# Keys packed as 64 + 13 for the transposes and attention products of a cross-attention and feed-forward block

### What is the reference?

```python
x = x + attention(layernorm(x), ctx)          # x: 2 x 2048 x 512, ctx: 2 x 77 x 512, 16 heads of 32
#   q = xn @ Wq.T + bq ; k = ctx @ Wk.T + bk ; v = ctx @ Wv.T + bv
#   softmax(q k^T / sqrt(32)) v, heads joined, @ Wo.T + bo
x = x + ffn(layernorm(x))                     # 512 -> 1408 -> 512
#   xq = quant(xn)   (one scale from the largest |xn| of the whole tensor)
#   h = quant(silu(xq @ Wgate_q.T) * (xq @ Wup_q.T))   (again one scale for all of h)
#   h @ Wdown_q.T    (weights quantized by row)
```

### Which lines change?

Eight heads form an octet. Their 8 x 77 probabilities are stored as 8 x 64 leading keys side by side, and the 8 x 13 last keys go into a zero-padded tile, `tails`, of eight strips of 16. An octet is then five chunks of 128 columns, each transposed into one bank and copied as 128 x 512 by ScalarE or (chunks 1, 3 and 6) by VectorE. The attention products of an octet are two over the tails (64 rows, 128 columns) and eight over 64 leading keys. v is stored to match, in both 64-row halves with the 13 last rows in the strips, moved there once by ten DMAs; its columns and the rows of Wo are permuted on input. The bn_stats of the x two tiles ahead stand singly behind the neg_max of each sub-block, no longer together behind the first attention step. The order of the second half of a tile is new and the same for all engines. The scores of sub-block 0 are now adjacent. `dev` has one buffer instead of two, except for the last two tiles; `bo_b` and the context's buffer lie in `wdT`, which makes the first turn into `wdT` wait for the last `res_bias`.

```diff
+SPLIT = 64
+TAIL = 16
+SPARED = TAIL - (KEYS - SPLIT)
+OCTETS = HEADS // (2 * GH)
+CHUNKS = GH + 1
+SECOND_HALF = [("Q", 0), ("T", 0), ("T", 1), ("T", 2), ("T", 3), ("Q", 1), ("T", 4), ("Q", 2), ("A", 0),
+               ("Q", 3), ("T", 5), ("T", 6), ("T", 7), ("T", 8), ("T", 9), ("O", 0), ("A", 1)]
+COPY1 = (1, 3, 6)
+LN2_AT = {("T", 3): "M", ("T", 4): "01", ("Q", 2): "23", ("A", 0): "R"}
...
+            def octet(t, k, o):
...
+                for a in range(2):
+                    ins = pool.tensor_tensor(
+                        tails[:, k, o, a * SPLIT:(a + 1) * SPLIT].rearrange("p (c n) -> p c n", n=TAIL)[:, :, SPARED:],
+                        raw[:, a::2, SPLIT:], heads[:, a::2].unsqueeze(2).to_broadcast([P, GH, KEYS - SPLIT]), ALU.mult)
+                done(ins, "tails")
+                after(pool, "tails", t, nth_half(t, k, o))
+                rows = pr[:, k, o * width:o * width + 2 * GH * SPLIT].rearrange("p (h n) -> p h n", n=SPLIT)
+                done(pool.tensor_tensor(rows, raw[:, :, 0:SPLIT], heads.unsqueeze(2).to_broadcast([P, 2 * GH, SPLIT]),
+                                        ALU.mult), "probs")
...
+            def pT_copy0(t, n):
+                after(act, "pT", t, n)
+
+                if n >= CHUNKS:
+                    after(act, "attn", t, 1)
                 else:
                     after(act, "attn", t - 1)
...
+                done(act.activation(pT[:, n % CHUNKS, :], t_bank(n), ACT.Copy), "pT_copy0")
...
             def abs_dev(t, par, k):
...
+                elif k:
+                    after(act, "ln2_max", t, k - 1)
...
-                        if s[1] == 1 and not first:
-                            w_whole(t, 0)
-                        if s[1] == 2:
-                            w_whole(t, 1)
+                    if s == ("Q", 1) and not first:
+                        w_whole(t, 0)
+                    if s == ("T", 8):
+                        w_whole(t, 1)
                     if s[0] == "A":
-                        o_lead(t, s[1])
+                        o_lead(t, 2 * s[1])
+                        o_lead(t, 2 * s[1] + 1)
...
+                    if nth2 is not None:
+                        ln1_stats(t + 2, par, nth2, k)
                     inv_sum(t, k, 0)
...
+                    if s == ("T", 3) and nth2 is not None:
+                        ln1_mean(t + 2)
...
-                    if s == ("A", 0) and nth2 is not None:
-                        ln1(t + 2, par, nth2)
...
+            def p_T(t, n):
...
+                for k in range(SUBS):
+                    if c < GH:
+                        first = o * 2 * GH * KEYS + c * P
+                        src = pr[:, k, first:first + P]
                     else:
+                        src = tails[:, k, o, :]
+                    m = pe.transpose(t_bank(n)[:, k * P:(k + 1) * P], src, ident[:, :])
+                done(m, "pT")
+
+            def attn(t, par, o):
+
+                for n in range(o * CHUNKS, (o + 1) * CHUNKS):
+                    after(pe, *copy_of(n)[:1], t, copy_of(n)[1])
+                if o:
+                    after(pe, "o_trail", t, 1)
                 else:
+                    after(pe, "o_trail", t - 1)
+                for a in range(2):
+                    rows = slice(a * SPLIT, (a + 1) * SPLIT)
+                    pe.matmul(ps[:, 6 + a, :], v_home(rows, 1 - a)[:, par, o, :], pT[rows, GH, :], start=True, stop=False)
+                for c in range(GH):
+                    for a in range(2):
+                        rows = slice(a * SPLIT, (a + 1) * SPLIT)
+                        m = pe.matmul(ps[HD * c:HD * (c + 1), 6 + a, :],
+                                      v_home(rows, a)[:, par, o, c * HD:(c + 1) * HD], pT[rows, c, :],
+                                      start=False, stop=True)
+                        if c == GH - 1:
+                            done(m, "attn")
...
                     scores(t, par, k, 0)
 
-                    if not last and k == SUBS - 1:
+                    if not last and k in (0, SUBS - 1):
                         x_T(t + 1, 1 - par, k)
+                    if k == 0:
+                        scores(t, par, k, 1)
                     if not (last and k in LAST_FILL.values()):
                         o_proj(t - 1, k)
```

More of the change, by code:

```diff
@@ L77 @@
     xT=KT, x_lead=KT, x_trail=KT, q_proj=KT, q_lead=KT, q_trail=KT,
-    scores=2 * SUBS, neg_max=2 * SUBS, exps=2 * SUBS, row_sum=SUBS, inv_sum=2 * SUBS, probs=2 * SUBS,
-    pT=2 * KT, pT_copy0=KT, pT_copy1=KT, attn=2 * KT, o_lead=KT, o_trail=KT, res_bias=1,
+    scores=2 * SUBS, neg_max=2 * SUBS, exps=2 * SUBS, row_sum=SUBS, inv_sum=2 * SUBS, tails=2 * SUBS, probs=2 * SUBS,
+    pT=OCTETS * CHUNKS, pT_copy0=OCTETS * CHUNKS - len(COPY1), pT_copy1=len(COPY1), attn=KT, o_lead=KT, o_trail=KT, res_bias=1,
     o_proj=SUBS, x1=SUBS, ln2_stats=SUBS, ln2_mean=SUBS, ln2_keep=1, ln2_var=1, ln2_rstd=1, neg_mean=1,
@@ L153, in build @@
         kbd = sb(s1, "kbd", [P, B, 2, KT, HK], F32R)
-        v_sb = sb(s1, "v_sb", [KEYS, B, C], F32)
+        v_sb = sb(s1, "v_sb", [P, B, C], F32)
         stage = sb(s1, "stage", [P, 2, I], F32)
         pr = sb(s1, "pr", [P, SUBS, HEADS * KEYS], F32)
-        pT = sb(s1, "pT", [KEYS, GH, TILE], F32)
-        bo_b = sb(s1, "bo_b", [P, C], F32)
-        dev = sb(s1, "dev", [P, 2, C], F32)
+        tails = sb(s1, "tails", [P, SUBS, OCTETS, P], F32)
+        pT = sb(s1, "pT", [P, CHUNKS, TILE], F32)
+        dev = sb(s1, "dev", [P, C], F32)
         neg_mean = sb(s1, "neg_mean", [P, SUBS], F32)
@@ L176, in build @@
         top.enter_context(s0)
-        sb(s0, "under_raw", [P, 4, 2, SUBS, C], F32)
+        sb(s0, "under_dev", [P, 2, 2, SUBS, C], F32)
+        dev_last = sb(s0, "dev_last", [P, 2, SUBS, C], F32)
+        sb(s0, "under_raw", [P, 2, SUBS, C], F32)
         kv_raw = sb(s0, "kv_raw", [P, 2, KT, C], F32)
@@ L201, in col, with dev_of @@
             return cst[:, c:c + 1]
-        ctx_sb = dev[:, :, :].rearrange("p s c -> p (s c)")[:, 0:KT * B * KEYS].rearrange("p (k n) -> p k n", k=KT)
+        ctx_sb = wdT[:, 2:5, :].rearrange("p k c -> p (k c)").bitcast(F32)[:, 0:KT * B * KEYS]\
+            .rearrange("p (k n) -> p k n", k=KT)
+        def dev_of(t, k):
+            if not isinstance(t, int) or t < TILES - 2:
+                return dev[:, :]
+            return dev_last[:, t % 2, k, :]
         ctx_k = pr[:, 0, 0:KT * B * KEYS].rearrange("p (k n) -> p k n", k=KT)
@@ L207, in build, with v_groups, v_home @@
         wq_raw, wo_raw = res[:, 0, :, :], res[:, 1, :, :]
+        bo_b = wdT[:, 0:2, :].rearrange("p k c -> p (k c)").bitcast(F32)
+        bv_b, v_whole = pT[0:KEYS, 0, :], pT[0:KEYS, 1:1 + B, :]
+        V_MOVES = 2 + P // TAIL
+        def v_groups(ap):
+            return ap.rearrange("p b (o a d) -> p b o a d", o=OCTETS, a=2)
+        def v_home(rows, a):
+            return v_groups(v_sb[rows, :, :])[:, :, :, a, :]
         PAIRS = I // P
@@ L264, in x_bank, with t_bank, copy_of @@
             return ps[:, 2 if k == KT - 1 else 0, :]
+        def t_bank(n):
+            return ps[:, 2 + n % 4, :]
+        def copy_of(n):
+            mine = [m for m in range(OCTETS * CHUNKS) if (m in COPY1) == (n in COPY1)]
+            return ("pT_copy1" if n in COPY1 else "pT_copy0"), mine.index(n)
         def s_bank(t, k, hf):
@@ L319, in turn_w @@
                     r = down_rows(t, u)
+                    after(sp, "res_bias", TILES - 1)
                     sp.dma_start_transpose(wdT[:, :, r * P:(r + 1) * P], w[:, 0:I]).then_inc(sem(f"turned{u}"), 16)
@@ L331, in store_x1, with move_v @@
                 sp.dma_start(pick(out_v[:, par], row), res[:, par, :, :]).then_inc(sem(f"st_x1{par}"), 16)
+            def move_v():
+                sp.wait_ge(sem("v_bias"), B)
+                sp.wait_ge(sem("tail0"), 2)
+                for a in range(2):
+                    sp.dma_start(v_home(slice(a * SPLIT, (a + 1) * SPLIT), a), v_groups(v_whole[0:SPLIT])[:, :, :, a, :])\
+                      .then_inc(sem("v_moved"), 16)
+                for j in range(P // TAIL):
+                    a, dims = j // GH, slice(j % GH * HD, (j % GH + 1) * HD)
+                    sp.dma_start(v_home(slice(j * TAIL + SPARED, (j + 1) * TAIL), 1 - a)[:, :, :, dims],
+                                 v_groups(v_whole[SPLIT:KEYS])[:, :, :, a, dims]).then_inc(sem("v_moved"), 16)
             def body(i, first, last):
@@ L351, in body @@
                     sp.dma_start(res[:, par, :, :], pick(x_v[:, par], i)).then_inc(sem(f"ld_r{par}"), 16)
+                    if first and par == 0:
+                        move_v()
                     if last and par:
@@ L419, in _ @@
             pool.memset(kbd[:, :, :, :, :].bitcast(F32), 0.0).then_inc(sem("kbd0"), 1)
+            pool.memset(v_sb[:, :, :], 0.0).then_inc(sem("tail0"), 1)
+            pool.memset(tails[:, :, :, :], 0.0).then_inc(sem("tail0"), 1)
             pool.wait_ge(sem("ident0"), 2)
@@ L458, in w_trail, with ln1_out @@
```

(132 more changed lines are left out.)

9 lines of the change are left out of this document (2 added, 7 removed).

### Where does the old version spend its time?

The page is one execution under the profiler, slowest core; times in us unless marked ns, Lnnn a source line. Parts: engine busy times, 40 slices in busy tenths (PEclk is TensorE's granted clock), DMA queues, the critical chain, the costliest instruction groups (busy, mean ns, idle before and its releaser), DMA issues.

```text
span 680.5 us, 11357 instructions
## 1 busy us (share of the span) xinstructions
PE 631.5 (93%) x3778; PEld 393.3 (58%) x3778; DVE 535.3 (79%) x1031; ACT 412.2 (61%) x1098; POOL 231.9 (34%) x166
## 2 busy tenths in 40 slices
PE   6797999999999999999998888999999999899996
PEld 4554777677687676776876654444444434344442
DVE  3855668979789789797886777798888978686986
ACT  1565467686586676865867565565555554399800
POOL 3752585474743954747434600000000000001110
PEclk9999999999899999999999699999999999999999
DMA  8701213233522631315217242301111023359757
GB/s 293 276 1 62 93 47 125 72 85 124 121 63 97 155 123 67 87 62 126 53 63 251 63 105 76 126 19 45 62 63 62 0 78 139 125 189 300 128 103 177
DMA packets 34611, 73.25 MB, mean 108 GB/s; under 512 B 19579, under 2 KB 20091, under 8 KB 29320
## 3 DMA queue, kind: packets, MB, share of 16 engines
q1 hardware_dynamic: 33384, 65.10, 29.2%
q0 software_dynamic: 1184, 7.61, 6.0%
HBM read 45.83 MB, written 22.55 MB: 100 GB/s over the span
## 4 chain that ended last, share of the span: by engine, by line
PE 74%; DVE 12%; DMA 5%; ACT 4%; issue 4%; SPq 0%; DVEq 0%; ACTq 0%
PE ps L1473 18%; PE ps L1219 13%; PE ps L1317 13%; PE ps L1294 9%; PE ps L1512 6%; PE ps L1276 6%; PE ps L1308 5%; DMA out<-x1in 2%; ACT pr L572 2%; PE ps L1236 2%; DMA res<-WqT 2%; PE ps L1502 1%; DMA h_dram<-hst 1%; PE ps L1418 1%; PE ps L1201 1%
## 5 line engine op out<-in xcount | busy, mean ns | idle before, releaser
L1473 PE MATMUL ps<-xqT,wguT 128*128 128x512 bf16 x704 | 154.9, 379 | 2.6 <-DVE hst L1115 1.9
L572 ACT ACTIVATE pr<-ps,nmx 128x77 f32<-128x77 f32 x512 | 134.1, 362 | 37.9 <-DVE nmx L843 36.4
L1473 PEld LDWEIGHTS ps<-xqT,wguT 128*128 128x128 bf16 x704 | 67.2, 98 | 86.9 <-DVE hs L1115 4.0
L1317 PE MATMUL ps<-wo,oT 128*128 128x512 f32 x384 | 102.5, 414 | 7.0 <-DVE oT L872 6.7
L708 ACT ACTIVATE sg<-ps,sgu_x 128x512 f32<-128x512 f32 x88 | 60.5, 687 | 78.7 <-PE ps L1473 73.7
L476 POOL TENSOR_TENSOR pr<-pr,inv 128x616 f32<-128x616 f32 x64 | 77.9, 1218 | 87.2 <-DVE inv L859 87.2
L1219 PE MATMUL ps<-xT,wq 128*128 128x512 f32 x384 | 98.5, 407 | 5.3 <-DVE xT L828 5.3
L513 POOL DMA_DIRECT2D out<-x1in x7 | 6.6, 936 | 246.0 <-DVE x1in L1161 246.0
L1317 PEld LDWEIGHTS ps<-wo,oT 128*128 128x128 f32 x384 | 71.4, 194 | 24.7 <-DVE oT L872 8.9
L1219 PEld LDWEIGHTS ps<-xT,wq 128*128 128x128 f32 x384 | 71.6, 193 | 20.9 <-DVE xT L828 3.9
L1294 PEld LDWEIGHTS ps<-ident,pr 128*77 128x77 f32 x512 | 56.4, 149 | 22.5 <-issue 20.3
(11 more groups left out here) (125 smaller groups left out, 888.5 us busy)
## 6 DMA issues: line engine op xcount, KB each, us to landing
res<-x SPq DMA_DIRECT2D x8, 1024.0 KB, 5.6
out<-res SPq DMA_DIRECT2D x8, 1024.0 KB, 4.3
x1in<-out SPq DMA_DIRECT2D x8, 1024.0 KB, 4.8
xin<-x SPq DMA_DIRECT2D x7, 1024.0 KB, 6.5
out<-x1in POOLq DMA_DIRECT2D x7, 1024.0 KB, 8.3
stage<-w_gu SPq DMA_DIRECT2D x11, 512.0 KB, 3.6
h_dram<-hst SPq DMA_DIRECT2D x22, 256.0 KB, 2.0
hs<-h_dram SPq DMA_DIRECT2D x2, 2816.0 KB, 11.1
```

What stands on the lines that cost most here:

```text
L572: m = act.activation(pr[:, k, h * KEYS:(h + 1) * KEYS], src, ACT.Exp, bias=nmx[:, k, at:at + 1], scale=-1.0, **sums)
L1317: m = pe.matmul(o_bank(t, k), oT[:, a, g, k * P:(k + 1) * P], wo[:, b, g, :], start=(g == 0 and s == 0), stop=(g == KT - 1 and s == 2))
L1473: m = pe.matmul(ps[:, 2 * GU_BANK[n] + part, :], wguT[:, k, part * I + it * P:part * I + (it + 1) * P], xqT[:, par, k, :], start=(k == 0), ...
```

### How fast was the old version?

| what | value |
|---|---|
| time, median of 3 executions (us) | 678.62 (676.13 to 681.29) |
| time of the profiled execution (us) | 682.16 |
| span of the profiled execution (us) | 680.5 |
| mean granted TensorE clock | 0.981 |
| PE busy | 631.5 us, 93% |
| DVE busy | 535.3 us, 79% |
| ACT busy | 412.2 us, 61% |
| POOL busy | 231.9 us, 34% |

### What was predicted before the run?

The prediction took TensorE to bound the attention stage: 3 us of transposes saved a tile, other gains and costs of 1 to 1.5 us each, about 20 us off over seven to eight tiles, giving 659 us (646 to 674, 8 in 10).

### Did it help?

The edit saved 2.3% of the run time.

The kernel after the change takes 661.98 us (median of 4, 661.44 to 663.49), against 677.51 us before in the same session: a ratio of 0.9765, 95% interval 0.9732 to 0.9798. That is 15.5 us less; the prediction was 659 us with 646 to 674.

What follows compares the result with a forecast made beforehand.

Steps and rivals of the forecast that it cites:

- TensorE bounds the attention stage, and what shortens its list shortens the tile: Attention stage: the 45 us chain over one tile is almost all matmuls, so less TensorE work means a shorter tile.
- the shorter copies: Attention tile: VectorE loses four 1.21 us copies and gets three of about 0.7; no saving was priced for this.
- 3 us of transposes off each tile: Attention tile: 64 transposes of 77 keys (7.6 us) become 40 of 128 columns (4.4 to 4.8 us), 3 us saved.
- The two 64-row halves run side by side, so the products cost the same: Attention products: if the halves overlap, about 2.1 us a half, 4.2 us a tile, and no change.
- The rival that put 690 us on their not overlapping: Attention products: halves not overlapping, tails alone, add some 4.8 us a tile, kernel 690 us; slower by over 1% had 0.08.
- Fewer issue gaps and no wait for oT: Attention tile: two attention steps instead of four, most of the 1.3 us oT wait gone; gain 1 to 1.5 us.
- the single dev buffer, w_whole (ScalarE's step on the weights) and GpSimd's small operations take as much: Attention tile: ScalarE-VectorE alternation, copies of chunks 8 and 9 around w_whole, and GpSimd's extra operations cost about 1 to 1.5 us.
- GpSimd's extra work as a pure cost: Attention tile: two small GpSimd operations more per half, counted within the cost of about 1 to 1.5 us.
- About 20 us over seven to eight tiles, the first and last weaker: Whole attention stage: 3 us a tile over seven to eight tiles, weaker first and last, gives about 20 us off.
- Moving v: Start of the kernel: moving v should hide behind the first tile's softmax; no cost was given.

### Why the time came out as predicted, and where the reasons failed

The measured 661.98 us lies within the forecast of 659 us, 646 to 674; it gave about 20 us off, and 15.5 came. Step by step:

*The main cause.* A tile of the attention stage was held at 45 us by two lists at once: TensorE's, with 64 transposes of the probabilities (7.9 us), and VectorE's in the second half of the tile, with four copies of transposed probabilities of 1.21 us each. Packing the keys shortened both, to 40 transposes (5.2 us) and three copies of 0.68 us. Fewer transposes alone were not enough: with 24 of them left out of the old kernel it still took 45.00 us a tile and 675.0 us in all; with those left out and VectorE's copies halved as well it took 42.78 us a tile and 661.4 us, the time of the change (ratio 0.9761 against 0.9765). They were also needed: with 24 transposes a tile made twice in the new kernel, all else of the change kept, the whole gain was gone (680.7 us). What shorter copies alone would give the old kernel stays open; its TensorE waited 1.6 us a tile for copies, so about that much is the most to expect from them.

*TensorE bounds the attention stage, and what shortens its list shortens the tile.* This step failed by half. The chain of waits had shown almost only matmuls, since TensorE did wait little (2.2 us of 45). But VectorE's timeline showed no idle time over 20 us of the second half, and the waits booked as issue ahead of the attention products were waits for VectorE's copies: they grew from 8.1 to 17.8 us over five tiles when the transposes were cut alone. The forecast had named the shorter copies and given them no price; a shorter list for VectorE was the condition for the 3 us.

*3 us of transposes off each tile.* The transposes fell by 2.7 us and the products rose by 0.2; TensorE's busy time fell by 2.2 us a tile, and a full tile fell from 45.06 to 42.85 us. Here the size was a little high.

*The two 64-row halves run side by side, so the products cost the same.* Right: 4.5 us a tile against 4.3. Eight head products in eight array tiles (16 instructions) took 1.09 us, where four products in four tiles had taken 1.06, and the two tail products 1.13 us. The rival that put 690 us on their not overlapping did not come. The Trainium skill, page "TensorEngine Tiling (Array Packing)", section "Tiling Modes", lists 64 x 32 as eight independent tiles; the trace agrees, with eight products in the time of four.

*Fewer issue gaps and no wait for oT (the transposed attention output) give 1 to 1.5 us; the single dev buffer, w_whole (ScalarE's step on the weights) and GpSimd's small operations take as much.* The gain came where it was named and was larger: the waits for copies and for oT went, 2.2 us a tile. The forecast read the wait for oT as 1.3 us, from ScalarE's and VectorE's rows of the chain; TensorE itself stood idle for 0.6 of it. Against this, a wait of 1 to 1.2 us for GpSimd's last probabilities came. About 0.6 us of it are the two small multiplications (without them 0.6 us were left). About 0.7 us are statistics that stand ahead of VectorE's reciprocal (with these put back behind the first attention step 0.4 us were left), and this term the forecast did not have. ScalarE's exponentials kept the transposes of x waiting for another 0.5 us a tile. The single dev buffer makes a chain of about 6 us between ScalarE and VectorE, but TensorE waited only about 0.4 us a tile behind it. So the two sides came near to each other, with some of the parts others than those named.

*GpSimd's extra work as a pure cost* was wrong as well. Without those two multiplications the kernel took 668.0 us, 6 us more than with them: the large multiplication then started 0.6 us earlier and met VectorE's small operations on 128 x 2 values, of which one took 0.95 us where it took 0.17. Here the forecast was lucky: a term that it booked as a cost kept 6 us off the time. In the old kernel small operations of VectorE were stretched in this way in each of five full tiles: six of them summed to 3.1 us in the tile from 272.17 to 317.11 us, and to 1.1 us in the new kernel's tile from 259.64 to 302.34 us. So about 2 of the 4.4 us by which VectorE's work of a tile fell come from a new order in time that the forecast did not price, and 2.8 from the copies. It is not what the old kernel lacked: with 24 transposes left out and VectorE's copies halved it kept the larger of these stretches (1.12 to 1.23 us) and still took 661.4 us.

*The statistics moved to the first half of a tile* gave little by themselves: 676.2 us in the old kernel, 2 us off, and 670.2 us with the transposes left out. Put back together behind the first attention step of the new order, they cost 47 us (709.1 us), since that step comes later there; so the new order relies on their being done early.

*About 20 us over seven to eight tiles, the first and last weaker.* Until the first gate product 16.4 us were won: 2.8 in the first tile, about 15 in the six that follow, and a loss of 1.3 us in the last one, where there are no projections of a next tile among the copies and TensorE waited 1.6, 1.3, 0.9 and 1.5 us for copies and for oT. Up to 2.7 us of the 15 may be the clock: two of these tiles in the profiled execution of before had a mean granted clock of 0.96 and about 1.4 us more of TensorE's time each, and none of after had. Moving v cost nothing that shows: the last attention step of the first tile began at 87.7 us, at 90.5 before.

### What carries over to other kernels?

A chain of waits made of one engine's work does not say that this engine alone binds: look whether a second engine's timeline has any idle time over the same stretch, and price the change on both lists. Leaving out the work that a change removes, in the old kernel, and putting it back, in the new one, are two short runs that show whether it is enough and whether it is needed. Work on an engine off the path can also help by keeping other work apart in time: taking it away cost 6 us here. A wait booked as issue ahead of a step that needs several semaphores may be a wait for the slowest of them.

### What did the hardware show?

Some small VectorE operations that read and write only SBUF stretch beside GpSimd's. In the old kernel a 128 x 2 operation took 1.13 us, from 296.81 to 297.94, while GpSimd's multiplication of 128 x 616 ran from 296.68 to 297.91:

```profile
296.81 1.13 DVE L775 TENSOR_SCALAR sgu<-wmax 128x2 f32 x1
```

```profile
296.68 1.23 POOL L476 TENSOR_TENSOR pr<-pr,inv 128x616 f32<-128x616 f32 x1 [1.61 <-DVE inv L859]
```

In the new kernel without the two multiplications into tails one took 0.95 us and ended with GpSimd's at 202.7 us; free of it they took 0.17 us. Not all do: at 291.8 us in the new kernel three operations on 128 x 4 or 128 x 8 values took 0.16 to 0.21 us while GpSimd normalized x. The Trainium skill, page "SBUF — State Buffer", section "Who interferes with whom", tells of a port pair that VectorE and GpSimd share as an exclusive lock: a VectorE instruction in a two-port mode, which tensor_scalar can enter, contends for it with GpSimd, and the later one blocks for the whole of the other's instruction. The ends of the stretched rows agree with that; that the lock is the reason was not tested by itself.

In the new kernel with the statistics put back together, two windows of TensorE ahead of and behind the same wait (the granted clock is the number behind POOL's):

```profile
221.74:232.40 10.66, 7.36 (x53) 4.90 (x53) 8.38 (x22) 7.28 (x12) 0.97 (x2) 1.00 0.44 124
232.41:242.20 9.79, 7.11 (x42) 3.21 (x42) 2.45 (x4) 1.08 (x2) 9.68 (x6) 0.74 0.48 137
```

TensorE waited 3.3 us at the end of the first; in the second, in which it waited another 2.7 us, the granted clock was 0.74 on average, a mix of 2.4 and 1.2 GHz, and the two tail products took 2.08 us where they took 1.13 at full clock. The run as a whole had 0.952 against 0.985 of the kernel after. The waits in a tile cost more there than their own length.
